# First query tile of a linear-attention and feed-forward kernel: key-value adds moved behind the norm chain, a projection group moved ahead of the norm transposes

**Trace summary.** The page is one execution under the profiler, slowest core; times in us unless marked ns, Lnnn a source line. Parts: engine busy times, 40 slices in busy tenths (PEclk is TensorE's granted clock), DMA queues, the critical chain, the costliest instruction groups (busy, mean ns, idle before and its releaser), DMA issues.

```text
span 2042.1 us, 40044 instructions
## 1 busy us (share of the span) xinstructions
PE 1962.6 (96%) x13765; PEld 921.3 (45%) x13765; DVE 1546.4 (76%) x2789; ACT 1044.2 (51%) x1767; POOL 435.0 (21%) x422
## 2 busy tenths in 40 slices
PE   6979999999999999999999999999999999999997
PEld 3544334444455434444455534444445553344443
DVE  6777775788987676588897677568888768656889
ACT  6675434555544453556554443456555434345564
POOL 3342000022344100012244300002224420000221
PEclk9999999999999999999999999999999999999999
DMA  5220000011121000001110000001111100000012
GB/s 183 84 104 1 1 2 10 11 57 36 41 64 32 1 1 11 0 26 56 42 61 28 27 1 1 11 0 62 36 35 55 47 7 1 1 11 11 31 41 73
DMA packets 33404, 66.58 MB, mean 33 GB/s; under 512 B 3190, under 2 KB 3324, under 8 KB 32764
## 3 DMA queue, kind: packets, MB, share of 16 engines
q1 hardware_dynamic: 33276, 64.89, 9.5%
HBM read 48.10 MB, written 16.78 MB: 32 GB/s over the span
## 4 chain that ended last, share of the span: by engine, by line
PE 86%; DVE 9%; issue 3%; ACT 2%; DMA 1%; POOL 0%; ACTq 0%; DVEq 0%; POOLq 0%
PE bank L406 84%; PE bank L446 1%; DVE xT L1429 1%; DVE arena L1511 1%; ACT arena L841 1%; DMA S<-in_L_attn_x 1%; DVE rt_t L1500 0%; DVE wqkv L1312 0%; DVE xat L1704 0%; DVE rt_t L1498 0%; DVE rt_y L1503 0%; DVE arena L1476 0%; ACT xat L841 0%; DVE wfc L1392 0%; DVE kvs L1526 0%
## 5 line engine op out<-in xcount | busy, mean ns | idle before, releaser
L841 ACT ACTIVATE arena<-bank 128x512 f32<-128x512 f32 (+1 forms) x600 | 345.4, 594 | 321.6 <-PE bank L406 296.7
L406 PE MATMUL bank<-wpj,arena 128*128 (+1 forms) x2048 | 485.0, 379 | 3.1 <-ACT xat L841 1.5
L406 PE MATMUL bank<-xT,wfc 128*128 (+1 forms) x2048 | 481.9, 379 | 0.0
L406 PE MATMUL bank<-xT,wqkv 128*128 128x512 f16 (+1 forms) x1536 | 355.6, 385 | 9.4 <-DVE xT L1429 7.9
L841 ACT ACTIVATE arena<-arena,wn 128x512 f16<-128x512 f32 x256 | 184.8, 722 | 290.7 <-PE bank L406 287.7
L406 PEld LDWEIGHTS bank<-wpj,arena 128*128 128x128 f16 x2048 | 195.9, 98 | 254.0 <-ACT xat L841 18.5
L1658 DVE SCALAR_TENSOR_TENSOR arena<-arena,wn 128x512 f16<-128x512 f32 x255 | 208.1, 816 | 133.0 <-ACT arena L841 128.3
L406 PEld LDWEIGHTS bank<-xT,wfc 128*128 (+1 forms) x2048 | 199.0, 98 | 241.7 <-issue 4.0
L406 PEld LDWEIGHTS bank<-xT,wqkv 128*128 128x128 f16 x1536 | 145.9, 99 | 202.7 <-issue 33.9
L1667 DVE TENSOR_TENSOR arena<-arena 128x512 f32<-128x512 f32 x239 | 212.4, 889 | 0.0
L1215 POOL TENSOR_TENSOR xat<-xat,S (+1 forms) x60 | 87.8, 1463 | 422.3 <-DVE xat L1712 422.3
(11 more groups left out here) (188 smaller groups left out, 2209.2 us busy)
## 6 DMA issues: line engine op xcount, KB each, us to landing
S<-in_L_attn_x SPq DMA_DIRECT2D x17, 1024.0 KB, 5.3
out<-xat SPq DMA_DIRECT2D x64, 256.0 KB, 2.0
kvb<-in_L_attn_x SPq DMA_DIRECT2D x62, 256.0 KB, 2.7
S<-in_L_attn_w_qkv SPq DMA_DIRECT2D x3, 1024.0 KB, 7.6
S<-in_L_ffn_W_fc SPq DMA_DIRECT2D x3, 1024.0 KB, 4.9
S<-in_L_ffn_W_proj SPq DMA_DIRECT2D x3, 1024.0 KB, 5.8
xat<-in_L_attn_w_out SPq DMA_DIRECT2D x1, 1024.0 KB, 12.2
xat<-in_L_ffn_W_fc SPq DMA_DIRECT2D x1, 1024.0 KB, 4.8
```

The costliest lines, as they stand in the source:

```text
L406: return nc.tensor.matmul(o, lhsT, rhs, start=start, stop=stop, skip_group_check=True, **kw)
L841: return nc.scalar.activation(o, i, f, **kw)
```

**Timings so far.**

| | before |
|---|---|
| time, median of 3 runs (lowest to highest) | 2046.03 us (2044.79 to 2048.68) |
| the profiled execution: time, span | 2043.9 us, 2042.1 us |
| granted TensorE clock, mean over the span | 0.992 |
| TensorE matmul busy | 1962.6 us (96%) |
| VectorE busy | 1546.4 us (76%) |
| ScalarE busy | 1044.2 us (51%) |
| GpSimd busy | 435.0 us (21%) |
| chain that ended last: TensorE, VectorE | 86%, 9% |

**Computes.**

```python
xn = layernorm(x)                                  # x: (4, 2048, 512), eps 1e-5
# attention with random features, 16 heads of 32, 64 features
q, k, v = split(einsum('bnh,oh->bno', xn, w_qkv))  # w_qkv: (1536, 512)
feat = lambda z: exp(einsum('bhnd,fd->bhnf', z, rf) / sqrt(64) - norm(z, axis=-1))
qf, kf = feat(q), feat(k)
kv  = einsum('bhnf,bhnd->bhfd', kf, v)
den = einsum('bhnf,bhf->bhn', qf, kf.sum(axis=2))
s   = einsum('bhnf,bhfd->bhnd', qf, kv) / (den + 1e-6) @ w_out.T + b_out
# feed-forward with weights rounded to -1, 0, 1
h   = layernorm(gelu(xn @ absmean(W_fc).T), ln_w, ln_b)   # 2048 wide
g   = silu(h @ absmean(W_proj).T)
out = x + s * g
```

**Change tried.** In the first query tile of each batch TensorE runs the second projection group and the norm transposes ahead of the two groups of block transposes. On VectorE the adds of the last key-value tile leave the end of that tile (both the one in the setup and the one in the loop over batches) and stand behind the first `split_low`, ahead of `norms_out`; the first `square_low` moves ahead of `kv_blocks`. The same instructions are run.

```diff
@@ TensorE, first_q_tile
                 square_sums(32 * b + 16, 8 * b + 4)
                 fill(0)
                 q_features(f, qk0, 0)
+                fill(1)
+                norms_T(4 * b, b)
                 for j in range(2):
                     kv_transposes(b, j)
-                norms_T(4 * b, b)
-                fill(1)
                 pe.wait_ge(v_nt, 4 * b + 1 + 1)
                 settle(pe, pe_own)
                 minus_norms(0)
@@ VectorE, first_q_tile
                 roots(8 * b + 4)
                 norm_rows(4 * b, 8 * b + 4)
                 split_low(u, h4, 0)
+                add_kv(b, snap(dve, 4 * b + TB - 1))
                 norms_out(4 * b)
+                square_low(h4, 0)
                 kv_blocks(b, 0)
                 kv_blocks(b, 1)
-                square_low(h4, 0)
@@ VectorE, kv_tile
                 if first_q:
-                    add_kv(b, n)
                     clear_blocks(b)
@@ VectorE, setup_tile
                 if t == 3:
-                    add_kv(0, t)
                     clear_blocks(0)
```

**After the run.** The kernel needs nearly the same time, 0.47% less.

| | before | after |
|---|---|---|
| time, median (lowest to highest), 6 runs each | 2045.41 us (2043.5 to 2048.68) | 2036.22 us (2033.83 to 2038.74) |
| ratio to before, 95% interval | | 0.9953 (0.9941 to 0.9964) |
| span of the profiled execution | 2042.1 us | 2034.5 us |
| TensorE matmul busy | 1962.6 us | 1960.6 us |
| granted TensorE clock, mean over the span | 0.992 | 0.992 |

The kernel is 9.19 us faster by the medians, 0.45% (0.47% by the ratio in the table).

The account below looks back on a forecast made before the run. The prediction took TensorE (96% busy) to bound the kernel nearly everywhere. Its terms, 6.9 + 3.4 - 1.6 = 8.7 us saved, gave 2037.3 us, 8 in 10 between 2033 and 2043.

Parts of the forecast that it names:

- TensorE's waits for the norms, 6.9 us in three batches, go: First query tile: the second projection group, 2.75 us, fills TensorE's 2.31 us gap before the norm transposes; 6.9 us saved.
- The lowered clock costs 1.7 us in each of two batches, 3.4 us: Second projection group in batches 2 and 3, slowed after TensorE's idleness, returns to full speed; 3.4 us saved.
- VectorE's chain from the square sums to the norms starts 1.5 us sooner: VectorE, first query tile: with the key-value adds moved back, the chain to the norms starts about 1.5 us sooner.
- New waits of 0.4 us in each of four batches, 1.6 us: First query tile: block transposes wait for the adds and the norms' copy is no longer covered; 1.6 us lost.
- The way to the other side: Block-transpose waits and later VectorE block copies delay the first attention step over 3 us per batch; about 2051 us; slower: 0.06.

**Why the prediction was right, and where a step was off.**

**The cause.** TensorE ran out of work while VectorE worked out the norms of the first query tile; in three of the four batches it stood still for 2.31 us ahead of the norm transposes, though a projection group of 2.75 us behind them needed nothing from those norms. In two of the three this group then also ran at a lowered clock. Moving the group ahead of the transposes filled the gap. With TensorE's order changed alone the kernel took 2035.3 us, against 2036.22 us with the whole change and 2044.56 to 2045.41 us before: the gain belongs to this half of the change.

**TensorE's waits for the norms, 6.9 us in three batches, go: right.** After the change TensorE no longer waits for the norms in any batch. In batch 1, where the clock was full before and after, the time from the first square sum to the first matmul that uses the norms (minus-norms) fell by 2.12 us, from 9.96 to 7.84. TensorE starts matmuls in the order in which they are issued, as the traces show: with TensorE's order changed alone the group started in the last batch at 1671.56, 2.38 us ahead of the last step of the norms (1673.94), so it needs nothing from them, and before the change it still began only behind the transposes that waited. This is what the Trainium skill states (PSUM — Partial Sum Buffer, "Engine vs sequencer instructions"): matmuls start and complete in program order. Two readings of the prediction were inexact. TensorE had not run out of work when VectorE took up the chain at 1675.74 in the last batch; its block transposes ended 2.00 us later, at 1677.74. And the first batch has no such wait because its first projection group ran at a lowered clock behind a setup wait of 2.20 us (4.44 us against 2.75 in batch 1), so that TensorE came to the transposes late. Neither enters the sum.

**The lowered clock costs 1.7 us in each of two batches, 3.4 us: right.** The group behind the gap ran for 4.39 us in batch 2 and 4.44 us in batch 3 at a mean granted clock of 0.61 to 0.63, and for 2.75 us in batch 1 at full clock. The prediction supposed that batch 2 was like batch 3, which it was: together 3.33 us more than at full clock. The timeline before for batches 1 and 2, and the windows of its second projection group there:

```profile
692.48 0.40 PE L535 MATMUL bank<-ident,nrm 128*128 128x128 f16 x4 [2.31 <-DVE nrm L1536]
...
1185.48 0.49 PE L535 MATMUL bank<-ident,nrm 128*128 128x128 f16 x4 [2.31 <-DVE nrm L1536]
1185.77 4.39 PE L406 MATMUL bank<-xT,wqkv 128*128 128x512 f16 x12
```

```profile
692.80:695.30 2.50, 2.50 (x14) 0.99 (x11) 2.44 (x7) 0.00 (x0) 0.00 (x0) 1.00 0.00 0
1185.90:1190.00 4.10, 4.10 (x13) 1.37 (x11) 2.63 (x7) 0.00 (x0) 0.00 (x0) 0.61 0.00 0
```

That the clock would not have fallen without the idleness is shown by filling the gap: with ten useless matmuls in it and the norms as late as before, all three groups took 2.75 us, and the kernel fell from 2044.56 to 2040.97 us. Why the same gap left the clock full in batch 1 no run shows. The two levels are 1.2 and 2.4 GHz; the trace has a granted clock of 0.50 throughout the group behind 2.55 us of idleness when VectorE's order was changed alone, and of 1.00 where the gap was filled. The Trainium skill (TensorE: Matmul & The Clock Gate, "Part 1: The HAM clock gate") has the idle engine at the lower level and the busy engine at the higher, and these two traces agree.

**VectorE's chain from the square sums to the norms starts 1.5 us sooner: right in size, of little use.** It started 1.74 us sooner (0.99 instead of 2.73 us behind the square sums in the last batch). The prediction let both moves share in removing the wait without saying which carried it. Given TensorE's new order, the new place of the key-value adds was worth 0.23 us in each of three batches (7.84 against 8.07 us from the square sums to minus-norms), some 0.7 us in all, which the medians of the runs don't resolve. And alone it was a loss: with VectorE's order changed alone the kernel took 2054.88 us against 2044.56, because the block transposes, then ahead of the norm transposes, waited 10.6 us for the adds.

**New waits of 0.4 us in each of four batches, 1.6 us: the step that missed.** The prediction had the block transposes wait for the adds and the copy of the norms stand exposed. But the chain that starts sooner also brings the adds forward, under the projection group: in the last batch they end at 1676.07, just when the norm transposes begin, and the block transposes follow those without a wait. They in turn cover the copy of the norms, which ends at 1676.92, 0.15 us ahead of minus-norms at 1677.07. What is left is some 0.14 to 0.2 us in a batch, which stands as no wait in the trace: in batch 1 the stretch shrank by 2.12 us where the idle time was 2.31. So this term was sized at 1.6 us and came to about 0.7.

**Sum.** 6.9 + 3.3 - 0.7 = 9.5 us by the rows of the two traces, less 0.5 us because the first projection group of batch 0, which the change does not touch, ran at a lower clock for longer in the later trace (4.94 against 4.44 us): 9.0 us. That group varies without the change as well: it took 4.74 us in the kernel with the filled gap, whose first batch has the instructions of before. The medians differ by 9.19 us; 8.7 were forecast. That the two lie so close is partly luck: in the profiled execution the 0.5 us lost in batch 0 hid part of the 0.9 us by which the new waits had been sized too large.

**The way to the other side did not happen.** The prediction's strongest way to a slower kernel was that the new waits and the later block copies on VectorE hold up the first attention step by more than 3 us in every batch. The copies do come later in the tile, but the first attention step is not held up: in the last batch it begins 3.99 us behind minus-norms (1677.07 to 1681.06), and 3.98 us before (1684.66 to 1688.64), with the clock full.

**What to carry to other kernels.**

Where an engine that works in a fixed order waits for another one's chain, look behind the wait for work that doesn't depend on it, and compare its length with the gap: here 2.75 us of matmuls for 2.31 us. Price an idle gap of TensorE with the slower matmuls behind it, which came to 1.7 us on top of 2.3 in two of three batches here. And when a producer's step is moved back, move its consumer back too: moving the adds behind the norm chain cost 10.3 us while the transposes that need them stood ahead of the norm transposes, and nothing once those stood behind.

**What the runs showed of the hardware that was not expected.**

- Ten useless matmuls (2.2 us) in a gap made the kernel 3.6 us faster (2044.56 to 2040.97): TensorE came out of the same stretch at full clock. The prediction of the change had not thought of this; it was forecast only for that run.
- A gap of one length did not always lower the clock: behind 2.31 us of idleness the group ran at full clock in batch 1 and at a lowered one in batches 2 and 3; behind 2.55 to 2.68 us, with VectorE's order changed alone, it was lowered in all four batches, with the group at 4.44 to 5.25 us. What else decides it these runs do not show.
